# Score masking on VectorE, scores issued ahead of the value product, inverse norms from log and exp, in a six-layer local-attention kernel

### What is the reference?

```python
x = x + rel_pos_attention(layernorm(x))            # 8 heads, 32 sequences of 128 x 128
x = x + cross_attention(ctx, layernorm(x), mask)   # 8 heads of 16
for i in range(6):                                 # on layernorm(x)
    x = attn_layer(shift_tokens(x), Wqkv[i], q_scale[i], k_scale[i], Wo[i]) + x
    x = ffn_layer(shift_tokens(x), ...) + x

def attn_layer(x, Wqkv, qs, ksc, Wo):              # 16 heads of 64
    q, k, v = split(x @ Wqkv)
    q = q / maximum(norm(q), 1e-12) * qs
    k = k / maximum(norm(k), 1e-12) * ksc
    q = q * cos * scale + rotate_half(q) * sin * scale
    k = k * cos / scale + rotate_half(k) * sin / scale
    sim = q @ k.T * 8.0
    sim = where(outside_band_of_32_back, -max, sim)
    return softmax(sim) @ v @ Wo
```

### What was edited?

Four things. (1) The band mask leaves TensorE: VectorE reads each head's scores from PSUM, adds the mask, writes the negated sums to `p` in SBUF and takes their minimum in the same instruction (`tensor_tensor_reduce`, four a unit, in place of one maximum over four heads); the exponential then works in place in SBUF with scale -1, and the score bank is waited for through `mx`, not `exp`. (2) On TensorE the scores are issued before the value product and the v projection. (3) The inverse norm is exp(-0.5 log) alone, without the Newton step, with another constant gain; the clamp of the sum of squares moves from VectorE to GpSimd. (4) In the first stage the expanded keys of cross-attention hold four heads' columns in place of eight: each of the two score matmuls contracts 64 partitions (its own heads) in place of 128, with the same number of columns.

```diff
@@ -35,7 +35,7 @@
 QK_SCALE = 8.0
-ROOT_GAIN = 2.0 ** 10
+ROOT_GAIN = 2.0 ** 8
 
@@ -90,7 +90,7 @@
 
-    return (np.arange(D)[:, None] // DX == np.arange(HX)[None, :]).astype(np.float32)
+    return (np.arange(D)[:, None] // DX % (HX // 2) == np.arange(HX // 2)[None, :]).astype(np.float32)
 
@@ -597,7 +597,8 @@
                     for j in range(2):
-                        last = nc.tensor.matmul(W1b[j][:, :], q2T[:, :], kexp[:, HALF * j:HALF * (j + 1), :].rearrange("p h n -> p (h n)"), start=True, stop=True)
+                        rows = slice(HALF * DX * j, HALF * DX * (j + 1))
+                        last = nc.tensor.matmul(W1b[j][:, :], q2T[rows, :], kexp[rows, :, :].rearrange("p h n -> p (h n)"), start=True, stop=True)
                     last.then_inc(S1["S2_mm"], 1)
@@ -831,8 +832,8 @@
                         pool.wait_ge(S1["S2_mm"], u1)
-                    nc.gpsimd.tensor_tensor(kexp[:, :, :], kT[:, :].unsqueeze(1).to_broadcast([128, HX, T]),
-                                            heads[:, :].unsqueeze(2).to_broadcast([128, HX, T]), ALU.mult).then_inc(S1["kexp"], 1)
+                    nc.gpsimd.tensor_tensor(kexp[:, :, :], kT[:, :].unsqueeze(1).to_broadcast([128, HALF, T]),
+                                            heads[:, :].unsqueeze(2).to_broadcast([128, HALF, T]), ALU.mult).then_inc(S1["kexp"], 1)
                 if on(-1):
@@ -867,14 +868,11 @@
         ss_log = sb("ss_log", [128, 2, 2, 2 * G])
-        root0 = sb("root0", [128, 2, 2, 2 * G])
-        root_sq = sb("root_sq", [128, 2, 2, 2 * G])
-        root_err = sb("root_err", [128, 2, 2, 2 * G])
         rn = sb("rn", [128, 4, 2, 2 * G])
...
         v_sb = sb("v_sb", [128, 8, G, DL])
-        mx = sb("mx", [128, 4, 2, G // 2])
+        mx = sb("mx", [128, 4, G])
         p = sb("p", [128, 4, G, T])
@@ -973,6 +971,15 @@
                     last.then_inc(L["T1"], 1)
+                if on(6):
+                    j = (k - 6) % 2
+                    pe.wait_ge(L["qkT"], n(6) + 1)
+                    if reused(first, k, 6, 1):
+                        pe.wait_ge(L["mx"], n(6))
+                    for h in range(G):
+                        r = slice(h % 2 * DL, h % 2 * DL + DL)
+                        last = nc.tensor.matmul(s_ps[:, h % 2, h // 2 * T:(h // 2 + 1) * T], qkT[r, j, h // 2, :], qkT[r, j, 2 + h // 2, :], start=True, stop=True)
+                    last.then_inc(L["S"], 1)
                 if on(9):
@@ -989,17 +996,6 @@
                     split_product(v_ps, [x[:, (k - 2) // UB % 2, :] for x in xs], [w[:, 2, g * G * DL:(g + 1) * G * DL] for w in wqkv]).then_inc(L["proj"], 1)
-                if on(6):
-                    j = (k - 6) % 2
-                    pe.wait_ge(L["qkT"], n(6) + 1)
-                    if reused(first, k, 6, 1):
-                        pe.wait_ge(L["exp"], n(6))
-                    for odd in range(2):
-                        nc.tensor.matmul(s_ps[:, odd, :], ident_bf[:, :], band_bf[:, :, :].rearrange("p h n -> p (h n)"), start=True, stop=False, skip_group_check=True)
-                    for h in range(G):
-                        r = slice(h % 2 * DL, h % 2 * DL + DL)
-                        last = nc.tensor.matmul(s_ps[:, h % 2, h // 2 * T:(h // 2 + 1) * T], qkT[r, j, h // 2, :], qkT[r, j, 2 + h // 2, :], start=False, stop=(h // 2 == 1), skip_group_check=True)
-                    last.then_inc(L["S"], 1)
                 if on(8):
@@ -1035,9 +1031,9 @@
                     act.wait_ge(L["ss_log"], m + 1)
-                    if reused(first, k, 3, 4):
-                        act.wait_ge(L["rn"], m - 1)
-                    nc.scalar.activation(root0[:, j, :, :], ss_log[:, j, :, :], ACT.Exp, scale=-0.5).then_inc(L["root0"], 1)
+                    if reused(first, k, 3, 8):
+                        act.wait_ge(L["rot"], n(3) - 6)
+                    nc.scalar.activation(rn[:, (k - 3) // 2 % 4, :, :], ss_log[:, j, :, :], ACT.Exp, scale=-0.5).then_inc(L["rn"], 1)
                 if on(5):
@@ -1061,11 +1057,8 @@
                     act.wait_ge(L["mx"], n(6) + 1)
-                    if reused(first, k, 6, 4):
-                        act.wait_ge(L["T2"], n(6) - 3)
                     for h in range(G):
-                        last = nc.scalar.activation(p[:, j, h, :], s_ps[:, h % 2, h // 2 * T:(h // 2 + 1) * T], ACT.Exp,
-                                                    bias=mx[:, j, h % 2, h // 2:h // 2 + 1], scale=1.0, accum_out=psums[:, j, h:h + 1])
+                        last = nc.scalar.activation(p[:, j, h, :], p[:, j, h, :], ACT.Exp, bias=mx[:, j, h:h + 1], scale=-1.0, accum_out=psums[:, j, h:h + 1])
                     last.then_inc(L["exp"], 1)
@@ -1101,34 +1094,20 @@
                 if on(1):
+                    if reused(first, k, 1, 4) and k % 2 == 1:
+                        dve.wait_ge(L["clamp"], P + 4 * i + (k - 1) // 2 - 1)
                     nc.vector.tensor_reduce(ss[:, (k - 1) // 2 % 2, (k - 1) % 2, :], sq[:, j, :, :], X_AXIS, ALU.add).then_inc(L["ssum"], 1)
-                newton = on(3) and k % 2 == 1
-                if newton:
-                    m, jm, jr = P + 4 * i + (k - 3) // 2, (k - 3) // 2 % 2, (k - 3) // 2 % 4
-                    dve.wait_ge(L["root0"], m + 1)
-                    nc.vector.tensor_tensor(root_sq[:, jm, :, :], root0[:, jm, :, :], root0[:, jm, :, :], ALU.mult).then_inc(L["root_sq"], 1)
                 if on(7):
...
                     nc.vector.reciprocal(ri[:, (k - 7) % 4, :], psums[:, (k - 7) % 4, :]).then_inc(L["ri"], 1)
-                if newton:
-                    dve.wait_ge(L["root_sq"], m + 1)
-                    nc.vector.scalar_tensor_tensor(root_err[:, jm, :, :], root_sq[:, jm, :, :], -0.5 * ROOT_GAIN ** 2, ssc[:, jm, :, :], ALU.mult, ALU.mult).then_inc(L["root_err"], 1)
                 if on(6):
-                    dve.wait_ge(L["S"], n(6) + 1)
                     if reused(first, k, 6, 4):
-                        dve.wait_ge(L["exp"], n(6) - 3)
-                    nc.vector.tensor_reduce(mx[:, (k - 6) % 4, :, :], s_ps.rearrange("p o (h n) -> p o h n", h=2), X_AXIS, ALU.max, negate=True).then_inc(L["mx"], 1)
-                if newton:
-                    dve.wait_ge(L["root_err"], m + 1)
-                    if reused(first, k, 3, 8):
-                        dve.wait_ge(L["rot"], n(3) - 6)
-                    nc.vector.scalar_tensor_tensor(rn[:, jr, :, :], root_err[:, jm, :, :], 1.5, root0[:, jm, :, :], ALU.add, ALU.mult).then_inc(L["rn"], 1)
-                if on(2) and k % 2 == 0:
-                    m, jm = P + 4 * i + (k - 2) // 2, (k - 2) // 2 % 2
-                    dve.wait_ge(L["ssum"], n(2) + 2)
-                    if reused(first, k, 2, 4):
-                        dve.wait_ge(L["ss_log"], m - 1)
-                    nc.vector.tensor_scalar(ssc[:, jm, :, :], ss[:, jm, :, :], 1e-24, None, ALU.max).then_inc(L["clamp"], 1)
+                        dve.wait_ge(L["T2"], n(6) - 3)
+                    wait_apart(dve, L["S"], n(6) + 1)
+                    for h in range(G):
+                        last = nc.vector.tensor_tensor_reduce(p[:, (k - 6) % 4, h, :], s_ps[:, h % 2, h // 2 * T:(h // 2 + 1) * T], band_f[:, :], -1.0, -3 * MASKED, ALU.add, ALU.min,
+                                                              mx[:, (k - 6) % 4, h:h + 1])
+                    last.then_inc(L["mx"], 1)
                 if on(8):
@@ -1164,6 +1143,12 @@
                     nc.gpsimd.tensor_tensor(rot[:, j4, :, :], own[:, j4, :, :], crossed[:, j4, :, :], ALU.add).then_inc(L["rot0"], 1)
+                if on(2) and k % 2 == 0:
+                    m, jm = l * (UNITS // 2) + 4 * i + (k - 2) // 2, (k - 2) // 2 % 2
+                    if reused(first, k, 2, 4):
+                        pool.wait_ge(L["ss_log"], m - 1)
+                    wait_apart(pool, L["ssum"], n(2) + 2)
+                    nc.gpsimd.tensor_scalar(ssc[:, jm, :, :], ss[:, jm, :, :], 1e-24, 0.0, ALU.max, ALU.add).then_inc(L["clamp"], 1)
                 if on(7):
```

More of the change, by code:

```diff
@@ L219, in build @@
         box_row = sb1("box_row", [128, D])
-        heads = sb1("heads", [128, HX])
+        heads = sb1("heads", [128, HX // 2])
         mrow = sb1("mrow", [128, B, T])
@@ L397, in build @@
         kT = sb1("kT", [128, T])
-        kexp = sb1("kexp", [128, HX, T])
+        kexp = sb1("kexp", [128, HX // 2, T])
         v2 = sb1("v2", [128, 2, HX, DX + 1])
@@ L898, in build @@
         L = {n: sem("l_" + n) for n in (
-            "w_attn w_ffn z wqkv_hi wqkv_split w1_hi w1_split tab xs_hi xs proj_qk proj square ssum clamp ss_log root0 root_sq root_err rn own_crossed rot0 rot v T1 qkT S mx exp ri pn T2 pT PV oT WO res").split()}
+            "w_attn w_ffn z wqkv_hi wqkv_split w1_hi w1_split tab xs_hi xs proj_qk proj square ssum clamp ss_log rn own_crossed rot0 rot v T1 qkT S mx exp ri pn T2 pT PV oT WO res").split()}
         Fm = {n: sem("f_" + n) for n in (
```

### What did one profiled run look like?

The page is one execution under the profiler, slowest core; times in us unless marked ns, Lnnn a source line. Parts: engine busy times, 40 slices in busy tenths (PEclk is TensorE's granted clock), DMA queues, the critical chain, the costliest instruction groups (busy, mean ns, idle before and its releaser), DMA issues.

```text
span 4872.0 us, 114175 instructions
## 1 busy us (share of the span) xinstructions
PE 4404.6 (90%) x33552; PEld 3380.6 (69%) x33552; DVE 3955.4 (81%) x8237; ACT 3046.9 (63%) x11581; POOL 2973.6 (61%) x3009
## 2 busy tenths in 40 slices
PE   7888887999998999989999989999899999899998
PEld 5676765777766777657777667777577776677775
DVE  5666666888878888778888788888788887888885
ACT  2444444777746777647777467777377775577773
POOL 2333334777746777647777467777377774577771
PEclk9999997999999999999999999999999999999999
DMA  4222220000000000000000000000000000000000
GB/s 138 75 84 70 80 74 18 0 0 0 0 19 6 0 0 0 0 24 1 0 0 0 19 6 0 0 0 0 24 1 0 0 0 18 6 0 0 0 0 18
DMA packets 75916, 82.96 MB, mean 17 GB/s; under 512 B 13622, under 2 KB 69396, under 8 KB 74836
## 3 DMA queue, kind: packets, MB, share of 16 engines
q1 hardware_dynamic: 75732, 80.87, 5.1%
HBM read 45.34 MB, written 35.52 MB: 17 GB/s over the span
## 4 chain that ended last, share of the span: by engine, by line
PE 53%; DVE 24%; issue 15%; ACT 5%; DVEq 1%; POOL 1%; DMA 0%; SPq 0%; ACTq 0%; POOLq 0%; PEldq 0%
PE bank_pair L1001 8%; PE bank L983 7%; PE bank L1016 7%; DVE pTl L1136 6%; PE bank L456 5%; PE bank L458 3%; PE bank L457 3%; DVE own_crossed L1092 3%; PE bank_pair L998 3%; PE bank L1008 3%; DVE own_crossed L1094 3%; DVE ss L1104 3%; PE bank L600 2%; ACT sc L625 2%; PE bank_pair L1211 2%
## 5 line engine op out<-in xcount | busy, mean ns | idle before, releaser
L1067 ACT ACTIVATE p<-bank_pair,mx 128x128 f32<-128x128 f32 x3072 | 1088.4, 366 | 654.4 <-DVE mx L1120 654.4
L1170 POOL TENSOR_TENSOR p<-p,ri 128x512 f32<-128x512 f32 x768 | 799.7, 1041 | 341.9 <-DVE ri L1112 341.9
L1166 POOL TENSOR_TENSOR rot<-own_crossed 128x512 f32<-128x512 f32 x768 | 983.3, 1280 | 29.4 <-DVE own_crossed L1094 29.4
L1120 DVE TENSOR_REDUCE mx<-bank_pair 128x4 f32<-128x512 f32 x768 | 528.7, 688 | 380.5 <-PE bank_pair L1001 369.8
L1160 POOL TENSOR_TENSOR rot<-rot,rn 128x512 f32<-128x512 f32 x768 | 804.2, 1047 | 32.4 <-DVE rn L1125 11.1
L983 PE MATMUL bank<-pTl,v_sb 128*64 128x128 f32 x6144 | 509.0, 287 | 217.8 <-DVE pTl L1136 217.3
L456 PE MATMUL bank<-wqkv_hi,xs_lo 128*128 128x512 f32 (+1 forms) x1536 | 668.4, 435 | 38.4 <-DVE own_crossed L1094 21.4
L1067 ACT ACTIVATION_READ_ACCUMULATOR p<-bank_pair,mx 128x1 f32 x3072 | 624.0, 203 | 0.0
L1045 ACT ACTIVATE qkT<-bank 128x512 f32<-128x512 f32 x768 | 456.4, 594 | 234.0 <-PE bank L974 234.0
L983 PEld LDWEIGHTS bank<-pTl,v_sb 128*64 128x64 f32 x6144 | 322.6, 137 | 375.5 <-DVE pTl L1136 235.7
L1001 PE MATMUL bank_pair<-qkT 64*128 64x128 f32 x6144 | 550.1, 298 | 0.0
(11 more groups left out here) (199 smaller groups left out, 8629.8 us busy)
## 6 DMA issues: line engine op xcount, KB each, us to landing
pos_scratch<-pos_sb SPq DMA_DIRECT2D x32, 1020.0 KB, 4.3
sc<-pos_scratch SPq DMA_DIRECT2D x32, 512.0 KB, 4.0
own_crossed<-in_L_ffn_Wqkv SPq DMA_DIRECT2D x6, 1536.0 KB, 6.7
ctx_sb<-in_ctx SPq DMA_DIRECT2D x32, 128.0 KB, 3.5
wo<-in_L_ffn_Wo SPq DMA_DIRECT2D x6, 512.0 KB, 7.1
mrow<-in_mask_BxS_fk SPq DMA_DIRECT2D x1, 2048.0 KB, 7.7
x_all<-in_x SPq DMA_DIRECT2D x4, 512.0 KB, 8.7
out<-res SPq DMA_DIRECT2D x8, 256.0 KB, 2.2
```

The costliest lines, as they stand in the source:

```text
L1067: last = nc.scalar.activation(p[:, j, h, :], s_ps[:, h % 2, h // 2 * T:(h // 2 + 1) * T], ACT.Exp, bias=mx[:, j, h % 2, h // 2:h // 2 + 1] ...
L1166: nc.gpsimd.tensor_tensor(rot[:, j4, :, :], own[:, j4, :, :], crossed[:, j4, :, :], ALU.add).then_inc(L["rot0"], 1)
L1170: nc.gpsimd.tensor_tensor(p[:, j, :, :], p[:, j, :, :], ri[:, j, :].unsqueeze(2).to_broadcast([128, G, T]), ALU.mult).then_inc(L["pn"], 1)
```

### What were the times without the change?

| | |
|---|---|
| median of three runs | 4880.51 us (4879.12 to 4882.11) |
| profiled execution, its span | 4873.85 us, 4872.0 us |
| busy share of the span: TensorE matmul, VectorE, ScalarE, GpSimd | 90%, 81%, 63%, 61% |
| first stage, 100 to 900 us: TensorE, VectorE, GpSimd busy | 680.30, 549.04, 304.35 us of 800 |
| chain of waits around 1609 us: score matmuls of one unit (64 rows each, 8 passes) | 0.65 us |
| same chain: transposes of one unit's probabilities (128 rows each, 4 passes) | 0.59 us |
| shortest and longest of the Newton step's second operation (16 elements a partition) | 174 and 1214 ns |

### What was expected?

TensorE and VectorE were taken to set attention's pace together, with TensorE binding after the change. 4880 us less 230 in attention and 32 in the first stage gave 4618 us, 8 in 10 between 4500 and 4770.

### Did it help?

Run time went down by 9.2%.

The changed kernel took 4430.15 us (median of four runs, 4428.38 to 4433.57) against 4879.82 us before: ratio 0.9081, 95% interval 0.9065 to 0.9096.

The account below looks back on a forecast made before the run.

Parts of the forecast that it names:

- What bounds attention before: Attention: TensorE (4.14 us busy) and VectorE (3.96) set the 4.44 us unit together, the scores passing from one to the other.
- What VectorE loses and gains: Attention, VectorE: loses 0.69 and 0.75 us a unit, gains 1.14 for four masked reductions; net 0.3 less, to about 3.7.
- The new pace: Attention: TensorE then binds near 4.1 us a unit, 0.3 us less over 768 units, 230 us.
- the earlier scores and the earlier release: Attention: scores issued earlier and their bank released earlier should take away most of VectorE's wait, 20.4 us in 200.
- First stage: Cross-attention scores: two 64-row matmuls can overlap, 1.0 us counted of a possible 1.8 a sequence, 32 us for 32 sequences.
- The rival: Attention, VectorE: masked reductions contend with GpSimd, 0.8 us more a unit, about 5460 us; chance of slower overall 0.11.

### Why was the prediction wrong: direction right, the new pace of attention mis-sized, and what made it possible not named?

The forecast was 4618 us, between 4500 and 4770; measured were 4430 us.

**What bounds attention before: right in kind.** It said that TensorE and VectorE set the pace together and that the scores pass between them. With the inverse norms changed alone (no Newton step, clamp on GpSimd) TensorE became 199 us of 200 busy and the kernel took 4632.08 us; with the norms put back into the changed kernel VectorE became 197 of 200 busy and it took 4704.58 us.

**What VectorE loses and gains: right in kind, the gain too small.** The forecast took off 0.69 us a unit for the maximum and 0.75 us for the clamp and two Newton operations, and put 1.14 us on for four masked reductions, to about 3.7 us. One masked reduction measures 283 ns, as priced, but four of them with their accumulator reads take 0.88 us, since neighbours overlap. VectorE's busy time is 3.51 us a unit.

**The new pace, TensorE near 4.1 us a unit, 0.3 us less: this is the step that failed.** That TensorE binds was right; the size was not. The measured pace is 3.92 us (51 units in 200 us after 45), and by the layers' length a unit lost 0.54 us where 0.3 us was forecast. The missing 0.24 us over 768 units are nearly the whole error of 188 us. Its own numbers gave 4.14 - 0.39 = 3.75 us of TensorE busy time, so 4.1 us kept all of TensorE's idle time, 0.31 us a unit before. Measured are 3.81 us busy and 0.11 us idle. Two things lie in the 0.54 us. With the inverse norms alone changed, 218 us beyond the first stage or 0.28 us a unit, TensorE no longer waits for VectorE's copy of the probabilities (13.6 us of 200 before). Masking and order together bring 202 us or 0.26 us a unit, and shorten TensorE's own work. The forecast had room for one of the two.

The distances from one q/k projection to the next on TensorE, 1500 to 1700 us, show it. Every fourth slot also holds an output product; the others are called short:

| kernel | short slots, us | with output product, us | time, us |
|---|---|---|---|
| before | 3.73 to 3.75 (21 of 33), else 4.46 to 5.45 | 5.74 to 6.02 | 4880 |
| norms alone changed | 3.73 to 3.75 | 5.73 to 5.87 | 4632 |
| changed, scores back behind the v projection | 3.50 to 3.72 | 6.26 to 6.32 | 4644 |
| changed | 3.35 to 3.37 | 5.86 to 5.90 | 4430 |
| changed, mask matmuls added on TensorE | 3.57 or 3.58 | 6.08 to 6.12 | 4587 |

**The main cause of the measured 450 us** is that TensorE, which sets the pace, lost its waits for VectorE and then part of its own work. Taken in one order, the steps are:

| step | us | time |
|---|---|---|
| first stage, from the start of attention in the traces | -30 | about 4850 (not run alone) |
| norms without the Newton step, clamp on GpSimd | -218 | 4632 |
| masking on VectorE, bank released by the maximum | +12 | 4644 |
| scores ahead of the value product | -214 | 4430 |

The shares depend on the order in which they are taken. Put back alone, the norms cost 274 us, the order 214 us, the two mask matmuls 157 us, and mask, maximum and bank release together 589 us, far more than 450 us in sum.

First, VectorE's small operations on the norms delayed its copy of the probabilities; between 1500 and 1700 us two of them took on average about three times their shortest length (0.55 and 0.53 us against 0.17 us).

Second, with masking on VectorE and the scores early, a short slot of TensorE falls from 3.74 to 3.35 us, all of it TensorE's own: it waits for no other engine at either length. (Over all slots the gain is 0.26 us a unit, since in those with an output product TensorE now waits 0.5 us for ScalarE's copy of v.) The mask matmuls are 0.22 us of that: adding them back beside VectorE's masking made a slot 3.58 us and the kernel 4587.31 us. The order is the other 0.16 us, for with the mask matmuls in both kernels a slot takes 3.74 us with the scores late and 3.58 us with the scores early, without a wait for another engine in either. Why the same matmuls take less time in the new order was not tried. So of the 214 us that the order brings, about half (0.15 us a unit, 115 us, an estimate from the 3.50 us slots) is TensorE's own time, and the rest is waits.

The early scores pay only with the score bank free in time. The masking part frees it at the maximum and not at the exponential. By itself that part gave nothing: the kernel took 4884.79 us with it and the first stage alone, 35 us more than the first stage alone would leave. But without it the early scores turn from 214 us of gain to a loss: the changed kernel with mask, maximum and release as before took 5018.62 us, 387 us above the same kernel with the scores late (4632.08 us), and TensorE stood about 0.6 us at the scores of most units for the exponential of the unit before. The step from 4632 to 4644 us is at the edge of the two intervals, and the two kernels were measured on different chips, so it is told as no gain, not as a loss.

The forecast named the earlier scores and the earlier release only as what takes away VectorE's wait for the scores, and put no time on them. That wait fell from 21.1 to 5.6 us in 200, as it said, but VectorE's idle time as a whole stayed at 21 us of 200, since it now waits elsewhere. The gain is TensorE's.

**First stage: the sum right, in part by luck.** Forecast were 1.0 us a sequence, 32 us; attention began 30 us earlier. But the 3.66 us that the forecast took for the pair of cross-attention score matmuls was read in a stretch of half clock. Two sequences of the kernel before and one of the changed kernel, each from its own timeline:

```profile
393.59 1.98 PE L600 MATMUL bank<-kexp,q2T 128*128 128x512 f32 x4 [0.44 <-DVE q2T L784]
...
414.95 3.66 PE L600 MATMUL bank<-kexp,q2T 128*128 128x512 f32 x4 [0.44 <-DVE q2T L784]
```

```profile
615.82 1.13 PE L601 MATMUL bank<-kexp,q2T 64*128 64x512 f32 x4 [0.44 <-DVE q2T L785]
```

At full clock (granted 1.00 around the first and in the last) the gain is 1.98 - 1.13 = 0.85 us, 27 us for 32 sequences. The rest goes with the clock: 16 of the 32 pairs of the kernel before took 3.2 us or more, and none of the changed kernel over 2.1 us. The Trainium skill, page "TensorEngine Tiling (Array Packing)", section "Theoretical Speedup", gives up to 2x where the small dimension is at most 64; the trace shows 1.75x at full clock.

**The rival did not happen.** It feared that the masked reductions would be held up by GpSimd as the Newton operations were, and come out near 5460 us. All 3072 of them took 259 to 294 ns. The Newton step's second operation, between 174 and 1214 ns in the kernel before, reads both inputs from SBUF; the masked reduction reads one from PSUM. One of the long ones in the kernel before, with the GpSimd instruction beside it:

```profile
1600.61 1.04 POOL L1160 TENSOR_TENSOR rot<-rot,rn 128x512 f32<-128x512 f32 x1
...
1600.77 0.91 DVE L1115 SCALAR_TENSOR_TENSOR root_err<-root_sq,ssc 128x16 f32<-128x16 f32 x1
```

It ends at 1601.68 us, 0.03 us after GpSimd's at 1601.65 us, and all 46 Newton operations and clamps of over 0.3 us between 1500 and 1700 us end like this, within 0.05 us after an instruction of GpSimd's. The Trainium skill, page "SBUF — State Buffer", section "Who interferes with whom", says that a VectorE instruction with at most one SBUF input, outside the modes that use both port pairs, does not contend with GpSimd, and that one with two SBUF inputs contends with a GpSimd instruction that reads SBUF; the trace agrees on both, with 259 to 294 ns for the one and 0.91 us in place of 0.17 us for the other. The clamp has a single SBUF input and stretched too, up to 1.25 us; in which mode it ran the trace does not show.

### What carries over to other kernels?

When two engines hand work to each other, the idle time between them is not a constant to subtract savings from: add up each engine's own work per unit, from start to start in slots where it waits for nobody, and take the fullest as the floor that a better order can reach. The order can change that floor too: the same matmuls took 3.74 us a slot in one order and 3.58 us in another. An earlier issue is worth something only if what it waits for is free by then, so look first at what releases its buffer: the same move gained 214 us with the bank freed at the maximum and cost 387 us with it freed at the exponential. Tiny VectorE operations that stretch beside a busy GpSimd are worth removing; here four of them a pair of units, three with both inputs in SBUF and a clamp with one, cost 218 to 274 us. And read several instances of a row, with their clock, before pricing with one.

### What did the runs show of the hardware that was not expected?

- The granted clock inside one cross-attention score pair. The kernel before, busy time in two short stretches (PE, PEld, DVE, ACT, POOL, then the granted clock), the pair of 3.66 us and one of 1.98 us:

```profile
414.95:416.70 1.75, 1.75 (x2) 0.72 (x3) 1.44 (x4) 0.00 (x0) 0.54 (x2) 0.55 0.00 0
...
437.00:440.00 3.00, 2.56 (x8) 1.11 (x7) 2.14 (x6) 0.95 (x2) 0.79 (x2) 1.00 0.00 0
```

  0.55 of full speed is the 1.2 GHz level for nearly the whole stretch, after TensorE had waited 0.44 us for `q2T`. The pair at 393.59 us waited as long and ran at full clock; between 380 and 500 us two of five such pairs ran slow. What made the clock fall there was not tried.
- The exponential on 128 x 128 elements takes 366 ns when it reads PSUM (scale 1) and 405 ns when it reads SBUF (in place, scale -1), 4 x 0.039 = 0.16 us a unit more on ScalarE. Whether that lengthens the 0.5 us that TensorE waits for ScalarE's copy of v in each slot with an output product was not tried.
- The masked reduction is two instructions, 283 ns and an accumulator read of 84 ns, but most of them start 0.21 us apart, so a unit's masking takes 0.88 us where the sum of both would be 1.47 us.
- The masking matmuls took 0.32 us from start to start in a slot, but adding them ahead of the scores lengthened the slot by only 0.22 us: the distance from the transposes to what follows them fell from 0.53 to 0.43 us.
- A clamp of 16 elements a partition varied from 163 to 1250 ns on VectorE in the kernel before and took 260 to 298 ns on GpSimd.
